# First pass of a four-layer graph network: new orders for VectorE, TensorE and ScalarE, and an earlier store

### What is the reference?

```python
h  = relu(x @ Wr1 + bl1)                 # first SAGE convolution, no messages
h2 = relu(h @ Wr2 + bl2)                 # second one
x1 = layernorm(x + h2)
x2 = layernorm(x1 + x1 @ w_bar + bbar)   # attention layer, only the self edge
x3 = layernorm(x2 + b2)                  # GCN layer, no messages
# and, per edge (sorted by destination), for the nodes that have edges:
h_dst = relu(segment_mean(x[src]) @ Wl1 + x[dst] @ Wr1 + bl1)
```

### What does the change do?

VectorE's list begins with `scale_x1` and `scale_y2`, both at distance 3 instead of 2; `take_h1` goes from distance 3 to 2. TensorE's list begins with `turn_x` and `turn_h1`; the turn of the source rows (`turn_s`) comes ahead of the mixed product (`mul_mix`). The turned destination rows (`turn_d`) go to bank 5 instead of bank 6, and the waits of the users of both banks are changed with it. ScalarE's list begins with `relu_h2` and `copy_x`, and ends with the squares of y2 and of the mixed product. The rows of h1 are stored at distance 3 instead of 4. No work is added or removed.

```diff
--- before.py
+++ after.py
@@ -1009,7 +1009,7 @@
 
                 feed_ends(0, 0, 0)
                 run(sp, ("e", -1, feed_ends), ("n", 0, load), ("e", 0, load_asked), ("n", 3, store(k.tab[1], X1R, x1, x1_out)),
-                    ("n", 4, store(k.tab[0], H1R, h1r, h1_out)), ("n", 4, store(k.tab[2], X2R, x2, x2_out)),
+                    ("n", 3, store(k.tab[0], H1R, h1r, h1_out)), ("n", 4, store(k.tab[2], X2R, x2, x2_out)),
                     ("n", 5, store(k.tab[3], X3R, x3, x3_out)), ("e", 5, store_h), ("e", 1, keep))
                 for s in (h1_out, x1_out, x2_out, x3_out):
                     for b in range(2):
@@ -1048,12 +1048,12 @@
 
                 def mul_h1(g, h, b):
                     pe.wait_ge(xt, g + 1)
-                    clear(g, 1, (xdt, "e", 1, 1), (h2t, "n", 1, 0))
+                    clear(g, 1, (h2t, "n", 1, 0))
                     nc.tensor.matmul(B[6][:, :], k.wr1[:, :], XT[b][:, :], start=True, stop=True).then_inc(h1_mul, 1)
 
                 def mul_h2(g, h, b):
                     pe.wait_ge(h1t, g + 1)
-                    clear(g, 1, (xdt, "e", 1, 1), (h2t, "n", 1, 0))
+                    clear(g, 1, (h2t, "n", 1, 0))
                     nc.tensor.matmul(B[6][:, :], k.wr2[:, :], H1T[b][:, :], start=True, stop=True).then_inc(h2_mul, 1)
 
                 def turn_e(bank, buf, done):
@@ -1074,12 +1074,12 @@
 
                 def turn_d(g, h, b):
                     pe.wait_ge(own_arrived[b], (h + 1) * 32)
-                    clear(g, 1, (h2t, "n", 1, 0), (xdt, "e", 1, 0))
-                    turn_e(B[6], XD[b], d_turned)
+                    clear(g, 1, (joined, "e", 2, 0), (xdt, "e", 1, 0))
+                    turn_e(B[5], XD[b], d_turned)
 
                 def mul_a(g, h, b):
                     pe.wait_ge(summed, g + 1)
-                    clear(g, 2, (joined, "e", 2, 0))
+                    clear(g, 2, (xdt, "e", 1, 1), (joined, "e", 2, 0))
                     mul_e(B[5], AG[b], k.wl1[:, :], a_mul)
 
                 def mul_b(g, h, b):
@@ -1095,8 +1095,8 @@
                                                 k.rank_steps[:, :], start=True, stop=True)
                     last.then_inc(ranked, 1)
 
-                run(pe, ("e", 1, turn_d), ("n", 1, turn_x), ("n", 2, mul_mix), ("n", 2, turn_h1), ("e", 1, turn_s),
-                    ("n", 1, mul_h1), ("e", 2, rank), ("n", 1, mul_h2), ("e", 1, mul_b), ("e", 2, mul_a))
+                run(pe, ("n", 1, turn_x), ("n", 2, turn_h1), ("e", 1, turn_d), ("e", 2, rank), ("n", 1, mul_h1),
+                    ("e", 1, turn_s), ("n", 2, mul_mix), ("n", 1, mul_h2), ("e", 1, mul_b), ("e", 2, mul_a))
 
             @block.scalar
             def _(act):
@@ -1125,12 +1125,10 @@
                 copy_x = on(XT, B[4], xt_turned, xt, ACT.Copy, [yt])
                 relu_h1 = on(H1T, B[6], h1_mul, h1t, ACT.Relu, [h1_turned, h2_mul], bias=k.bl1_col[:, 0:1])
                 relu_h2 = on(H2T, B[6], h2_mul, h2t, ACT.Relu, [yt], bias=k.bl2_col[:, 0:1])
-                copy_d = on(XDT, B[6], d_turned, xdt, ACT.Copy, [b_mul])
-                run(act, ("e", 4, relu_h), ("n", 4, spread(sp3, y3, tile_of(Y3))),
-                    ("n", 2, relu_h2), ("n", 3, spread(sp2, y2, tile_of(Y2))), ("e", 1, copy_d),
-                    ("n", 1, copy_x),
-                    ("n", 2, spread(sp1, mixed, lambda b, j: B[2 + j // 2][:, (j % 2) * 2 * D:(j % 2) * 2 * D + D])),
-                    ("n", 1, relu_h1))
+                copy_d = on(XDT, B[5], d_turned, xdt, ACT.Copy, [b_mul])
+                run(act, ("n", 2, relu_h2), ("n", 1, copy_x), ("n", 4, spread(sp3, y3, tile_of(Y3))), ("e", 1, copy_d),
+                    ("n", 1, relu_h1), ("e", 4, relu_h), ("n", 3, spread(sp2, y2, tile_of(Y2))),
+                    ("n", 2, spread(sp1, mixed, lambda b, j: B[2 + j // 2][:, (j % 2) * 2 * D:(j % 2) * 2 * D + D])))
 
             @block.vector
             def _(dve):
@@ -1217,9 +1215,9 @@
                     v.tensor_copy(k.before[:, bass.ds(g * 2, 2)], B[0][:, SLOTS:2 * SLOTS + 2:SLOTS + 1]
                                   ).then_inc(matched, 1)
 
-                run(dve, ("e", 3, join), ("n", 2, add_y), ("n", 3, take_h1), ("n", 3, scale_x2),
-                    ("n", 4, scale_x3), ("n", 3, add_y3), ("e", 1, total), ("n", 2, scale_x1),
-                    ("e", 2, match), ("n", 2, scale_y2), ("e", 1, add_bias))
+                run(dve, ("n", 3, scale_x1), ("n", 3, scale_y2), ("n", 2, add_y), ("e", 3, join), ("n", 2, take_h1),
+                    ("e", 1, total), ("n", 4, scale_x3), ("e", 2, match), ("n", 3, scale_x2), ("n", 3, add_y3),
+                    ("e", 1, add_bias))
 
                 n = [0]
```

### Where does the old version spend its time?

One profiled execution on the slowest core, in us unless ns is written; L12 is line 12 of the kernel. 1 busy time (PEld: TensorE's weight loads), 2 busy tenths in 40 slices (PEclk: granted clock), 3 DMA queues, 4 the chain that ended last, 5 costly groups with the idle time before them and its releaser, 6 DMA issues. The chain is left out here.

```text
span 2922.2 us, 61506 instructions
## 1 busy us (share of the span) xinstructions
PE 2287.9 (78%) x12592; PEld 1690.7 (58%) x12592; DVE 2067.2 (71%) x5247; ACT 1753.3 (60%) x6849; POOL 1700.4 (58%) x1751
## 2 busy tenths in 40 slices
PE   1588888888887575599960799997888868888886
PEld 1266666666665565465540577776666645565654
DVE  6699999999999688789988555553777743333333
ACT  0378888888887476655530466765777734434443
POOL 1266666666674777577731122224666637777776
PEclk9599999999999799799985799998999978888888
DMA  1067777777776677655530367775666632222221
GB/s 34 24 207 238 239 240 241 240 239 238 237 239 226 169 202 196 168 138 146 145 83 0 102 203 212 206 204 162 198 205 200 207 81 68 70 70 71 71 71 53
DMA packets 579218, 463.37 MB, mean 159 GB/s; under 512 B 103985, under 2 KB 469416, under 8 KB 579130
## 3 DMA queue, kind: packets, MB, share of 16 engines
q1 hardware_dynamic: 534792, 374.84, 41.9%
q0 software_dynamic: 43904, 87.26, 11.6%
q10 hardware_dynamic: 462, 0.60, 0.1%
HBM read 233.63 MB, written 231.21 MB: 159 GB/s over the span
## 5 line engine op out<-in xcount | busy, mean ns | idle before, releaser
L961 POOL DMA_INDIRECT dn_XS<-x,dn_ends x196 | 194.8, 994 | 236.5 <-PE dn_bank L1061 146.9
L839 POOL DMA_INDIRECT gi_XS<-tab,gi_src_now x196 | 207.0, 1056 | 102.2 <-issue 59.0
L821 POOL DMA_INDIRECT gc_XS<-tab,gc_src_now x196 | 202.4, 1033 | 102.1 <-PE gc_bank L758 60.7
L961 POOL DMA_INDIRECT dn_XD<-x,dn_ends x196 | 223.2, 1139 | 60.2 <-issue 60.2
L2048 POOL DMA_INDIRECT out<-gi_OUT,gi_now x196 | 209.9, 1071 | 59.7 <-issue 58.8
L1040 PE MATMUL dn_bank<-pair_mix,dn_YT 128*128 128x256 f32 x784 | 194.8, 391 | 49.5 <-DVE dn_YT L1142 49.1
L876 ACT ACTIVATE dn_sp_square<-dn_Y 128x128 f32<-128x128 f32 x784 | 230.0, 296 | 1.6 <-DVE dn_Y L1163 1.3
L821 POOL DMA_INDIRECT s_XS<-tab,s_src_now x196 | 190.9, 974 | 56.3 <-issue 45.1
L821 POOL DMA_INDIRECT ga_XS<-tab,ga_src_now x196 | 186.1, 950 | 63.8 <-issue 54.5
L856 DVE TENSOR_TENSOR_SCAN gi_AG<-same,gi_AG,gi_MS 128x512 f32<-128x512 f32 (+1 forms) x48 | 61.7, 1285 | 198.9 <-ACT gi_MS L2145 198.9
L1040 PEld LDWEIGHTS dn_bank<-pair_mix,dn_YT 128*128 128x128 f32 x784 | 141.4, 190 | 86.7 <-issue 40.8
(11 more groups left out here) (403 smaller groups left out, 7839.0 us busy)
## 6 DMA issues: line engine op xcount, KB each, us to landing
dn_X<-x SPq DMA_DIRECT2D x98, 256.0 KB
tab<-dn_X1R SPq DMA_DIRECT2D x98, 256.0 KB, 3.3
tab<-dn_H1R SPq DMA_DIRECT2D x98, 256.0 KB, 3.4
tab<-dn_X2R SPq DMA_DIRECT2D x98, 256.0 KB, 3.7
tab<-dn_X3R SPq DMA_DIRECT2D x98, 256.0 KB
x_own<-dn_XD SPq DMA_DIRECT2D x98, 128.0 KB
tab<-dn_HR SPq DMA_DIRECT2D x98, 128.0 KB
s_XD<-tab SPq DMA_DIRECT2D x49, 256.0 KB
```

The costliest lines, as they stand in the source:

```text
L821: pool.indirect_dma_start(self.bufs[b][:, j * T:(j + 1) * T], None, self.table, bass.IndirectOffsetOnAxis(ap=self.now[b][:, j:j + 1], axis ...
L839: pool.indirect_dma_start(self.bufs[b][:, j * T:(j + 1) * T], None, self.table, bass.IndirectOffsetOnAxis(ap=self.now[b][:, j:j + 1], axis ...
L961: pool.indirect_dma_start(buf[b][:, j * T:(j + 1) * T], None, x, bass.IndirectOffsetOnAxis(ap=ends[b][:, j, which:which + 1], axis=0)).the ...
```

### How long did it take before?

| | |
|---|---|
| median of 3 executions | 2929.96 us (2925.14 to 2931.44) |
| profiled execution: own time / span | 2923.9 us / 2922.2 us |
| busy over the whole span: PE, DVE, ACT, POOL | 78%, 71%, 60%, 58% |
| granted TensorE clock, mean | 0.915 |

### What did the forecast say?

VectorE was taken to set the pace; a new wait, about 2.0 to 2.2 us more in each of some 97 rounds, adds 205 us, giving 3135 us, range 3090 to 3180.

### Did it help?

Run time went up by 11.7%.

| | before | after |
|---|---|---|
| median | 2927.82 us | 3271.36 us (3254.55 to 3275.63, 4 executions) |
| span of the profiled execution | 2922.2 us | 3269.8 us |
| granted TensorE clock, mean | 0.915 | 0.853 |

The changed kernel takes 1.1172 times as long (95% interval 1.114 to 1.1205): slower by 343 us, where 205 us more than before were forecast and 3180 us was the top of the range.

What follows compares the result with a forecast made beforehand.

Steps and rivals of the forecast that it cites:

- That VectorE sets the pace, and an order can win little: VectorE is busy 285.66 of 300 us; an order can at best remove its waits, the largest 0.16 us a round.
- The loop: Inside one round, the destination rows' turn into bank 5 waits for `join`; rank, h1, source-row turn and VectorE's `total` follow.
- The size of the wait: Before VectorE's running sum: chain about 2.85 us less 0.69 of `take_h1`, a new wait of 2.15 us each round.
- No second wait on top: TensorE, 261.50 of 300 us busy, and ScalarE, 245.91, fit into rounds of 10.3 us, so no further wait is expected.

### Why the prediction had the direction right and the size wrong

The main cause of the 343 us is a new wait of VectorE in each round of the first pass, for a chain of four TensorE stages that can start only when VectorE's `join` has read bank 5. With `join` alone moved back to the head of VectorE's list, and nothing else undone, the kernel took 2908.93 us instead of 3271.36. With the turned destination rows alone put back into bank 6, so that they don't wait for `join`, it took 2921.33 us. Some 165 of the 343 us came on top because this wait leaves TensorE idle and the chain behind the idle stretch then runs at half clock.

**That VectorE sets the pace, and an order can win little.** Right. It was busy 286 of 300 us before. What the new orders win apart from this wait is 0.66%: the run with `join` first came out about 20 us below the kernel before (2929.49 us in the ten executions beside it).

**The loop.** Right, in all its stages: `join`, turn of the destination rows, rank product, h1 product, turn of the source rows, running sum. The wait before the sum grew from 0.16 to 3.76 us in a round, and only `take_h1`, 0.68 us, lay in the gap. That the rank product is a part of it shows in the run that moved it behind the turn of the source rows: the wait fell to 2.12 us, the time to 3122.18 us. A part of that fall is the clock, which was at its full level for the h1 product in 19 of 58 rounds there and in 2 of 51 with the whole change.

**The size of the wait.** Wrong; this is the step that failed. The prediction took the four stages' durations from rows of the kernel before, at a granted clock of 1.00, made 2.85 us of them, and so 2.15 us of wait and 205 us in all. It did not ask what the wait does to TensorE. While VectorE gets through to `join`, TensorE stands still, 2.57 and 3.35 us in the two rounds that were read and 3.2 us in the mean (161.6 us in 51 rounds). In the one round the granted clock fell to 0.50, 1.2 of 2.4 GHz, 0.5 us after it had started again, in the other 0.9 us before, and the chain runs at that level: 1020 ns for each instruction of the h1 product instead of 594, and 557 ns instead of 353 for each of the rank product. The chain took 4.15 us in the round that was read, the wait 3.76 us in the mean. The Trainium skill says in "TensorE: Matmul & The Clock Gate", section "What's actually happening", that the low level is the default and activity releases it; the trace agrees for the way back up, as TensorE worked without a gap from 503.73 us and the clock was at 0.50 up to 507.7 us and at 1.00 from there.

The run that fills this idle time with two products of constants, 1.56 us in a round, shows the share: clock at 1.00, chain 2.60 us, wait 2.01 us, 3106.77 us in all. Thus the clock cost 3271.36 - 3106.77 = 165 us, and the loop at the full clock 3106.77 - 2908.93 = 198 us. Against the kernel before (2927.82 us) the other orders give 19 us back, so the terms, which are differences of the same times, add up to the whole: 165 + 198 - 19 = 344, where 343.5 us were measured. Without the clock the change would have cost 179 us, where 205 were forecast. The added products lie in time in which TensorE waited, and it still waited 1.77 us behind them in the round that was read, so they hardly blur this split.

**No second wait on top, since TensorE and ScalarE fit into the longer rounds.** Right: ahead of every other group of VectorE's instructions the idle time is at most 5.3 us in 51 rounds, 0.10 us each. The second cost came without a second wait, through the durations of the stages in the first one.

### What carries over to other kernels?

When a bank or buffer gets a new user, follow the wait that comes with it across the engines: from the stage that frees it, through everything that stands behind the waiting stage in its engine's order, to the first stage that the freeing engine waits for. What that engine has in its own list between the two must be as long as the chain; here 0.68 us stood against 2.6, and moving one stage made it 3.1. Where such a wait leaves TensorE idle in every round, 2.3 to 3.7 us here, price the chain behind it at half clock too, and read the granted clock of the round in pieces, not only its mean.

### What did the runs show of the hardware?

The granted clock can fall behind a stand-still of only 2.5 us, and the fall can land on the work behind it: in one round it was 1.00 during the idle stretch and in the first 0.5 us of work, and 0.50 from then for some 3.5 us of continuous work. So the low level can meet the stages behind a wait even where the idle stretch itself shows none. In the next round, with 3.35 us idle, the clock fell 0.9 us before the work began and was still at 0.50 behind it.

The length of a stand-still alone does not decide. With the whole change, two of 51 rounds kept the h1 product at its full speed, both behind 3.3 us of idle time. With the rank product moved, 2.27 us of idle time came ahead of an h1 product of 1.91 us in one round and of 1.07 us in another. In the run with the added products a stand-still of at most 1.8 us in each round left the clock at 1.00, and so did stand-stills of at most 0.9 us ahead of the same turn in the run with `join` first. What decides between these lengths stays open.
